# Layer 3's low part of B: subtracted by GpSimd instead of VectorE

## What was changed

The subtraction leaves VectorE's program at each of its five places (three by name, and one in the loop for elements 3 to 7) and becomes an instruction of GpSimd with the same operands, wait and signal. In GpSimd's loop it stands behind the identities of layer 1's weight of element b + 3 and ahead of the split of A of element b + 1; the last one stands behind the loop.

```diff
@@ gpsimd
+            def lower_b3(b):
+                pool.wait_ge(b3_hi_ready, b + 1)
+                nc.gpsimd.tensor_tensor(b3_cat[0:G, b % 2, :], ab3_raw[0:G, b % 2, B_COLS], b3_cat[0:G, b % 2, :].bitcast(F32), ALU.subtract).then_inc(b3_lo_ready, 1)
...
             for b in range(B - 1):
                 if b + 3 < B:
                     add_identity_w1(b + 3)
+                lower_b3(b)
                 split_a3(b + 1)
+            lower_b3(B - 1)
@@ vector
-            def lower_b3(b):
-                dve.wait_ge(b3_hi_ready, b + 1)
-                subtract(b3_cat[0:G, b % 2, :], ab3_raw[0:G, b % 2, B_COLS], b3_cat[0:G, b % 2, :]).then_inc(b3_lo_ready, 1)
-
...
             lower_w3(3)
-            lower_b3(0)
             lower_h3(0)
             lower_w1(2, 0)
...
             lower_x2T(1)
-            lower_b3(1)
             result(0, slice(0, D))
...
             lower_x2T(2)
-            lower_b3(2)
             lower_w1(4, 0)
...
                 if b == B - 1:
                     result(b - 1, slice(0, D))
-                lower_b3(b)
                 if b + 2 < B:
                     lower_w1(b + 2, 0)
```

## The program it belongs to

```python
def _L3_cond_ref(x, weight, bias, lora_a_weights, lora_b_weights, scaling_factors, adapter_id):
    base = jnp.einsum('bsi,oi->bso', x, weight) + bias
    a_sel = lora_a_weights[adapter_id]
    b_sel = lora_b_weights[adapter_id]
    scale = scaling_factors[adapter_id]
    low = jnp.einsum('bsi,bri->bsr', x, a_sel)
    delta = jnp.einsum('bsr,bor->bso', low, b_sel)
    return base + scale[:, None, None] * delta
...
x = x + _L0_cond_ref(x, ...)   # linear, and an adapter of rank 16
x = x + _L1_cond_ref(x, ...)   # a weight for each element
x = x + _L2_cond_ref(x, ...)   # masked mean, convolution, sigmoid: x * gate
x = x + _L3_cond_ref(x, ...)
```

## Baseline

| what | value |
|---|---|
| median of 3 runs (lowest to highest) | 95.69 us (95.27 to 96.35) |
| the profiled execution, its own time | 94.94 us |
| its span in the trace | 92.6 us |
| granted TensorE clock | 1.0 |
| busy: PE, DVE, ACT, POOL | 87.6, 74.7, 55.1, 31.2 us (95%, 81%, 60%, 34%) |

### Its profile

The page is one execution under the profiler, slowest core; times in us unless marked ns, Lnnn a source line. Parts: engine busy times, 40 slices in busy tenths (PEclk is TensorE's granted clock), DMA queues, the critical chain, the costliest instruction groups (busy, mean ns, idle before and its releaser), DMA issues.

```text
span 92.6 us, 1620 instructions
## 1 busy us (share of the span) xinstructions
PE 87.6 (95%) x479; PEld 73.2 (79%) x479; DVE 74.7 (81%) x132; ACT 55.1 (60%) x102; POOL 31.2 (34%) x55
## 2 busy tenths in 40 slices
PE   4997999999999999899999999999999999999970
PEld 3795888888888988687888888888888888888960
DVE  3454999999999999787999999997897578851840
ACT  6113638996999996588968448447538533226100
POOL 3022500050379640495570695930601301400000
PEclk9999999999999999999999999999999999999999
DMA  1879999999996999997485785028026025110023
GB/s 40 233 197 313 375 390 399 407 395 370 357 348 183 348 175 417 421 416 255 145 302 159 229 285 184 0 113 226 22 35 209 0 39 202 48 65 0 0 113 117
DMA packets 10042, 19.76 MB, mean 213 GB/s; under 512 B 942, under 2 KB 3506, under 8 KB 10034
## 3 DMA queue, kind: packets, MB, share of 16 engines
q1 hardware_dynamic: 9872, 19.54, 62.7%
q10 hardware_dynamic: 162, 0.13, 0.4%
HBM read 17.57 MB, written 2.10 MB: 212 GB/s over the span
## 4 chain that ended last, share of the span: by engine, by line
PE 55%; DVE 21%; DMA 8%; SPq 6%; ACT 4%; issue 2%; DVEq 0%; ACTq 0%
DMA x_raw<-xT_dram 8%; PE bank L852 7%; PE bank L862 7%; DVE b_cat L472 7%; PE bank L853 7%; PE bank L812 7%; PE bank L807 7%; PE bank L808 6%; PE bank L896 4%; DVE w_lo L472 4%; PE bank L824 4%; DVE x1T_lo L543 4%; DVE x_lo L472 3%; SPq L176 2%; ACT x_hi L311 2%
## 5 line engine op out<-in xcount | busy, mean ns | idle before, releaser
L472 DVE TENSOR_TENSOR w_lo<-w_raw,w_hi 128x1024 fp32r<-128x1024 f32 (+2 forms) x18 | 15.5, 873 | 0.5 <-ACT w_hi L322 0.4
L472 DVE TENSOR_TENSOR x_lo<-x_raw,x_hi 128x1024 fp32r<-128x1024 f32 (+2 forms) x17 | 15.4, 923 | 0.2
L852 PE MATMUL bank<-w_hi,x2T_hi 128*128 128x512 f32 x28 | 11.3, 404 | 0.0
L853 PE MATMUL bank<-w_lo,x2T_hi 128*128 128x512 f32 x28 | 11.0, 393 | 0.0
L266 POOL TENSOR_TENSOR a_scaled<-ab_raw 128x64 f32<-128x64 f32 x8 | 4.1, 515 | 20.4 <-DMA ab_raw<-ab_dram 20.4
L280 POOL TENSOR_TENSOR x_raw<-x_raw,identity_halo 128x256 f32<-128x256 f32 x8 | 8.3, 1043 | 5.9 <-DMA x_raw<-w1T_dram 5.9
L389 ACT CAST x2T_hi<-bank 128x512 fp32r<-128x512 f32 x8 | 4.7, 588 | 8.4 <-PE bank L824 8.4
L280 POOL TENSOR_TENSOR w_raw<-w_raw,identity_halo 128x256 f32<-128x256 f32 x8 | 5.6, 709 | 11.8 <-DMA w_raw<-w1T_dram 11.8
L336 ACT CAST w_hi<-w_raw 128x1024 fp32r<-128x1024 f32 x8 | 8.4, 1051 | 0.0
L336 ACT CAST x_hi<-x_raw 128x1024 fp32r<-128x1024 f32 x8 | 8.3, 1051 | 0.0
L472 DVE TENSOR_TENSOR x2T_lo<-bank,x2T_hi 128x512 fp32r<-128x512 f32 x8 | 5.5, 687 | 3.0 <-ACT x2T_hi L389 3.0
(11 more groups left out here) (127 smaller groups left out, 224.1 us busy)
## 6 DMA issues: line engine op xcount, KB each, us to landing
w_raw<-w1T_dram SPq DMA_DIRECT2D x8, 512.0 KB, 6.6
x_raw<-w1T_dram SPq DMA_DIRECT2D x8, 512.0 KB, 5.1
ab_raw<-ab_dram SPq DMA_DIRECT2D x8, 288.5 KB, 3.1
out_dram<-w_raw SPq DMA_DIRECT2D x7, 256.0 KB, 3.2
w_raw<-ab_dram SPq DMA_DIRECT2D x6, 288.0 KB, 5.9
x_raw<-xT_dram SPq DMA_DIRECT2D x2, 512.0 KB, 7.3
w_raw<-w3T_dram SPq DMA_DIRECT2D x4, 256.0 KB, 5.3
w_raw<-w0T_dram SPq DMA_DIRECT2D x3, 256.0 KB, 5.3
```

Source lines behind the costliest of these rows:

```text
L472: return nc.vector.tensor_tensor(out_, full, hi.bitcast(F32), ALU.subtract)
L852: nc.tensor.matmul(ps, hi[:, tokens(c)], w3_hi[:, c, :], start=(c == 0), stop=False)
L853: nc.tensor.matmul(ps, hi[:, tokens(c)], w3_lo[:, c, :], start=False, stop=False)
```

## Timing with the edit

The edit cost 1.4% of the run time.

The kernel became slower: a median of 96.40 us (95.77 to 97.01, 4 runs) against 96.02 us (95.27 to 97.17, 4 runs) of the kernel before. The ratio is 1.0135, with a 95% interval of 1.0078 to 1.0193; it goes by fast runs alone, to which the 97.17 us of before doesn't belong, and so it isn't the quotient of the two medians (1.004). The single runs listed give a smaller loss: 96.40 us is 0.7% above the median of the three other runs of before (95.69 us), and 1.0% above that of 25 later runs of it (95.47 us). So the direction is surer than the size. The profiled execution took 95.77 us, and its span is 94.0 us, where that of before was 92.6.

The account below looks back on a forecast made before the run. The prediction took TensorE to set the end from the first layer 3 on, so moving about 6 us off VectorE would save little: 95.69 - 0.1 = 95.6 us, 8 times in 10 between 95.0 and 96.4.

Parts of the forecast that it names:

- VectorE's work mostly has time to spare: From the first layer 3 on: TensorE sets the end, so VectorE's 75 us of work mostly has time to spare.
- A saving on the path of about 0.1 us: At the start of element 2's layer 1: about 0, at most 0.2 us saved on the path; nothing after it.
- the one place that it did look at: Element 2's layer 1, where VectorE still holds TensorE: w1's subtraction ends at 43.94 us, its matmul starts at 44.09.
- GpSimd's 1.1 us for one subtraction: Each of eight 32x512 subtractions on GpSimd: 1.1 us, estimated from 0.63 us for an identity add of 256 columns.
- That it has room, and that nothing it makes arrives late: GpSimd is busy a third of the span; low B, A's split and identities are wanted only later.
- The other side: GpSimd's later identities (41.18 us) stretch w1's subtraction from 1.38 to about 2 us; TensorE waits: 97.0 us, slower 0.10.

## Looking back

### Why the prediction was wrong

The forecast was 95.6 us, 0.1 us less than the kernel before; the kernel became slower, by a ratio of 1.0135 (1.0078 to 1.0193).

The main cause: VectorE's instructions with two inputs in SBUF hardly overlap with GpSimd's moved subtraction, or with the identities behind it that it pushes back; one of the two engines waits. Taking the subtractions from VectorE saved it 6.29 us, and its other instructions grew by 7.5 us. Between 44 and 58 us VectorE had no room for that, and gave TensorE the masked row sum of element 3 late; TensorE's convolution of elements 2 and 3, which needs it for their gates, started at 58.06 us instead of 56.66 (span 94.0 and 92.6). With the row sum reading PSUM, so that it has one SBUF input, and GpSimd's work left as it is, the ratio fell from 1.0135 (1.0078 to 1.0193) to 0.9946 (0.9895 to 0.9998); with that edit alone, without GpSimd's subtractions, it was 0.9978 (0.9928 to 1.0027).

- **"VectorE's work mostly has time to spare", because TensorE is busy in nearly every slice: this step failed.** A saturated TensorE says that VectorE is in time, not by how much. The busy time of each engine in a stretch says it: of before from 44 us to the convolution, and of after likewise (columns: stretch, its length, then PE, PEld, DVE, ACT and POOL, each with its instructions, granted clock, DMA share, GB/s).

```profile
44.00:57.00 13.00, 12.96 (x75) 10.82 (x75) 12.81 (x22) 9.04 (x16) 8.08 (x10) 1.00 0.72 230
```

```profile
44.00:58.50 14.50, 13.68 (x76) 10.55 (x75) 14.31 (x20) 9.37 (x16) 12.94 (x14) 1.00 0.66 205
```

  VectorE was busy for 12.81 of 13.00 us before the change, and the sum that TensorE takes at the end of that stretch was ready 0.26 us early. After it, VectorE fills 14.31 of 14.50 us with fewer instructions, and TensorE has the idle time. Behind that stretch the step held: of the kernel before,

```profile
58.50:92.00 33.50, 31.24 (x189) 26.29 (x187) 23.69 (x41) 13.99 (x27) 6.36 (x14) 1.00 0.27 82
```

  VectorE was busy for 23.69 of 33.50 us, and the traces of after and of every variant of it lost no more than 0.1 us there.
- **A saving on the path of about 0.1 us, "and nothing after it": wrong.** The sum put VectorE's waiting for GpSimd at nothing. At the one place that it did look at, the subtraction of w1 ahead of element 2's layer 1, the forecast held: the matmul started at 44.14 us after 44.09. But from there to the row sum, six of VectorE's instructions grew, by 0.39, 0.61, 0.45, 1.00, 0.32 and 0.39 us (three subtractions of w1 and three row sums), 3.16 together; the two subtractions of B that had stood among them took 1.10 + 0.67 = 1.77. The difference of 1.39 us is most of the 1.56 us by which the row sum of element 3 was ready later (57.96 after 56.40 us); the convolution, which had started 0.26 us behind the sum and now starts 0.10 us behind it, came 1.40 us later. Of the 3.16 us, 1.61 stand beside the moved subtraction itself (two row sums), and 1.55 beside the identities.
- **GpSimd's 1.1 us for one subtraction, from the identities' 0.63 us for half the columns:** nearly right where it didn't wait (1.27 to 1.29 us), too small in company (mean of 1.59, up to 2.13), since GpSimd waits too. That it has room, and that nothing it makes arrives late, was right: with the row sum reading PSUM, TensorE waits for nothing that GpSimd makes, although GpSimd's order is that of the kernel after.
- **The other side was named, at 97.0 us and a chance of one in ten:** GpSimd's later identities stretch VectorE's instructions until TensorE waits a few times. The mechanism was the one found; the place was not, and it was one wait, of 0.81 us. The subtraction of w1 named for it took 1.23 us, less than its 1.38 before; the row sums of elements 1 to 3 and later w1 subtractions paid.
- **Where the loss is made:** with only elements 0 to 2 on GpSimd the ratio was 1.0138 (1.0063 to 1.0213), as with all eight. With only 3 to 7 it was 1.0048 (1.0006 to 1.0090). Its profiled execution lost nothing behind the convolution of elements 2 and 3, though a VectorE row sum there took 1.78 us beside GpSimd: VectorE was busy for 24.26 of the 33.50 us from 58.50 us on. Part of that 0.5% isn't explained.

The Trainium skill states this rule in "SBUF — State Buffer", section "SBUF: two separate sides": VectorE and GpSimd share a pair of SBUF ports as an exclusive lock, which a VectorE instruction with two SBUF inputs contends for with a GpSimd instruction that reads SBUF, and the loser waits in full. By that rule the two kinds of row sum differ as they did; the trace agrees, with 1.63 us (both inputs in SBUF) against 0.74 us (one in PSUM) beside the same 1.29 us of GpSimd.

### What to carry to other kernels

Work moved from VectorE to GpSimd can come back to VectorE as waiting if both read SBUF, as 7.5 us did here for the 6.29 us moved: count the moved instruction's time on GpSimd as time that VectorE may have to wait, and set it against what VectorE saves. Before a move, look up VectorE's busy time in the stretch where it happens and the margin of each result that TensorE takes from it; a saturated TensorE doesn't show that margin. If GpSimd has to read SBUF beside a full VectorE, let VectorE's second input come from PSUM where it still lies there.

### What the runs showed of the hardware

- A VectorE row sum over 512 columns took 0.73 to 0.78 us undisturbed, and 1.63 to 1.78 us beside GpSimd's subtraction of 32x512. In the kernel after, an add on only two columns took 1.24 us there (at 60.11 us; 0.16 or 0.17 us where GpSimd was idle): it ends at 61.35, GpSimd's subtraction at 61.32. So it is waiting, not a shared rate. This add has one input tensor and a constant, so two SBUF inputs aren't the only case that waits; what else decides it, no run here shows.
- VectorE instructions with an input in PSUM kept their time at every place: 0.75 us for x1T_lo, 0.67 to 0.69 for x2T_lo.
- GpSimd waits as well: its subtraction took 1.27 to 1.29 us where it didn't wait, and 1.87 and 2.13 us when VectorE had begun a w1 subtraction just before it. The profile books such waiting as busy time on both engines, so busy shares overstate the work there.
